# First loads, decay coefficients, selection copies and load order rearranged in an eight-core transformer kernel

## The edit

Three small loads (angles, gates, decay) are issued from ScalarE's queue rather than SyncE's. ScalarE takes the decay's exponential ahead of the norm's square. VectorE no longer waits for GpSimd's first decay step in the middle of the angle steps. GpSimd's selection copies fill both pairs in one instruction (7 rather than 14), and the decay steps are split into two groups placed otherwise between them. `rope` and `qkscale` are loaded ahead of the packing DMAs, and the later weight loads change places. `S_WIDE` goes from 28 to 24, matmuls of `keep_warm` are added, the selection matmuls of the keys are reordered, and `ATT` is filled anew. `DIRECT_PIECES` is empty before and after, so that all maxima travel by DMA in both.

```diff
--- before.py
+++ after.py
@@ -78,8 +78,8 @@
 MAX_PIECES = [(0, 1), (1, 1), (2, 2), (4, 2), (6, 1), (7, 1)]
 DIRECT_PIECES = ()
 PV_BANK, MISC_BANK = 6, 7
-S_WIDE, ST_NARROW = 28, 34
-S_WARM = (2, 2, 2, 2, 2, 2, 1, 1, 1)
+S_WIDE, ST_NARROW = 24, 34
+S_WARM = (2,) * 9
 
 
 def s_bank(slot):
@@ ATT: the planned places of the steps @@
...
-    "values": (1904, 2082, 2234, 2397, 2686, 3073, 3151, 3230, 3373, 3509, 3587, 3667, 3973, 4072, 4150, 4186),
...
+    "values": (1713, 1858, 2016, 2141, 2563, 2944, 3020, 3091, 3234, 3370, 3446, 3523, 3819, 3919, 3995, 4028),
...
-    "normalize": (2684, 3798, 3985, 4402)}
...
+    "normalize": (2618, 3651, 3793, 4243)}
@@ -404,7 +404,7 @@
         y_out = sem("y_out")
 
         N_FRONT, N_MATS, N_MASKS, N_LAYER = 16, 16, 48, 16 * (3 + 6 * LAYERS)
-        N_PICKS = 5 + 7 * PICKED + 2 * PICKED
+        N_PICKS = 5 + 7 + 2 * PICKED
         N_FILLS = 9
         N_TABLES = 6 * LAYERS
         N_PACKED = 16 * (12 + 8)
@@ -506,11 +506,8 @@
         def _(sp):
             sp.dma_start(xT[:], d["x"]).then_inc(x_in, 16)
             sp.dma_start(center, d["center"]).then_inc(front_in, 16)
-            sp.dma_start(angle_in[:, 0:3], d["angle"][:, TOK:TOK + 3]).then_inc(angle_loaded, 16)
-            sp.dma_start(angle_in[:, 3:5], d["angle"][:, 0:2]).then_inc(angle_loaded, 16)
             sp.dma_start(mats[:, 6:8], d["mats"][:, 5:7]).then_inc(ident_in, 16)
             sp.dma_start(mats[:, 1:6], d["mats"][:, 0:5]).then_inc(mats_in, 16)
-            sp.dma_start(dec_in[:], d["decay"][:, TOK:TOK + 5]).then_inc(dec_loaded, 16)
             for par in range(2):
                 sp.dma_start(causal_in[rows_of(par)],
                              d["masks"][:, 0:2, :].rearrange("(h r) s q -> r h s q", h=2)).then_inc(causal_loaded, 16)
@@ -534,6 +531,8 @@
             for dst, name in ((b2[:], "b2"), (ln_gb[:], "ln_gb"), (b1[:], "b1")):
                 sp.dma_start(dst, d[name]).then_inc(layer_in, 16)
             load_attention(0)
+            sp.dma_start(rope[:], d["rope"]).then_inc(rope_in, 16)
+            sp.dma_start(qkscale[:], d["qkscale"]).then_inc(rope_in, 16)
 
             sp.wait_ge(a_filled, 2)
             sp.wait_ge(dec_filled, 2)
@@ -560,12 +559,9 @@
                     sp.dma_start((qS if first < PICKED else qP)[extra_rows(par, EXTRA_Q, MAX_DIM), first:first + n, :],
                                  mT[3 * n * par:3 * n * (par + 1), i % 2, :]).then_inc(a_max_in[i], 16)
                 if i == 1:
+                    load_mlp(1)
+                if i == 2:
                     load_attention(1)
-                if i == 2:
-                    sp.dma_start(rope[:], d["rope"]).then_inc(rope_in, 16)
-                    sp.dma_start(qkscale[:], d["qkscale"]).then_inc(rope_in, 16)
-                if i == 3:
-                    load_mlp(1)
 
             for j, (_, half) in enumerate(JOBS):
                 t0 = HT * half
@@ -621,6 +617,9 @@
                 pool.wait_ge(gate_exp, 2)
                 pool.tensor_scalar(dec[:, 2:3], dec[:, 1:2], 1.0, None, ALU.add).then_inc(dec_steps, 1)
                 pool.tensor_tensor(dec[:, 9:10], dec[:, 0:1], dec_in[:, 2:3], ALU.mult).then_inc(dec_steps, 1)
+
+            def decay_parts():
+
                 pool.wait_ge(gate_steps, 3)
                 pool.wait_ge(dec_steps, 2)
                 pool.tensor_tensor(dec[:, 4:5], dec[:, 9:10], dec[:, 3:4], ALU.mult).then_inc(dec_steps, 1)
@@ -633,14 +632,15 @@
                     pool.wait_ge(dec_steps, 5 + 3 * m)
                     pool.tensor_tensor(left, src, prod_m, ALU.add).then_inc(dec_steps, 1)
 
+            decay_coefficients()
+            by_pair = ident.rearrange("p (b n) -> p n b", n=PAIRS)[:, 0:PICKED]
             for side, p3, slots in ((0, 0, slice(0, 3)), (0, 1, slice(3, 5)), (0, 2, slice(5, 6)),
                                     (1, 0, slice(0, 4, 3)), (1, 0, slice(5, 6)), (1, 1, slice(1, 5, 3)), (1, 2, slice(2, 3))):
-                for pair in range(PICKED):
-                    into = pick[:, side, p3, pair, :].rearrange("p (b z) -> p b z", z=SLOTS)[:, :, slots]
-                    source = ident[:, pair:P:PAIRS].unsqueeze(2).broadcast_to([P, P // SLOTS, into.shape[2]])
-                    pool.tensor_copy(into, source).then_inc(picks_made, 1)
-                if side == 0 and p3 == 2:
-                    decay_coefficients()
+                into = pick[:, side, p3].rearrange("p n (b z) -> p n b z", z=SLOTS)[:, :, :, slots]
+                source = by_pair.unsqueeze(3).broadcast_to([P, PICKED, P // SLOTS, into.shape[3]])
+                pool.tensor_copy(into, source).then_inc(picks_made, 1)
+                if side == 1 and slots == slice(0, 4, 3):
+                    decay_parts()
             for side, slot, top in ((0, EXTRA_K, DEC_ROWS // 2), (1, EXTRA_Q, 0)):
                 for pair in range(PICKED):
                     into = pick_dec[0:DEC_ROWS, side, pair, :].rearrange("p (a d z) -> p a d z", a=2, z=SLOTS)
@@ -716,14 +716,17 @@
                 act.wait_ge(ln_log, n + 1)
                 act.activation(rstd[:, cols], lnv[:, cols], ACT.Exp, scale=-0.5).then_inc(ln_rstd, 1)
 
+            act.dma_start(angle_in[:, 0:3], d["angle"][:, TOK:TOK + 3]).then_inc(angle_loaded, 16)
+            act.dma_start(angle_in[:, 3:5], d["angle"][:, 0:2]).then_inc(angle_loaded, 16)
+            act.dma_start(dec_in[:], d["decay"][:, TOK:TOK + 5]).then_inc(dec_loaded, 16)
             act.preload_act_table_set(LOG_EXP)
             act.wait_ge(angle_loaded, 32)
             act.activation(gate[:, 0:1], angle_in[:, 0:1], ACT.Exp, scale=-1.0).then_inc(gate_exp, 1)
+            act.wait_ge(dec_loaded, 16)
+            act.activation(dec[:, 0:2], dec_in[:, 0:2], ACT.Exp, scale=-1.0).then_inc(gate_exp, 1)
             ln_square(LN_ATT)
             act.wait_ge(fills, 2)
             ln_rsqrt(LN_ATT)
-            act.wait_ge(dec_loaded, 16)
-            act.activation(dec[:, 0:2], dec_in[:, 0:2], ACT.Exp, scale=-1.0).then_inc(gate_exp, 1)
 
             act.wait_ge(angle_steps, 6)
             act.activation(a_sin[:], theta[:, 3, :], ACT.Sin, scale=angle_in[:, 1:2]).then_inc(angle_sin, 1)
@@ -925,11 +928,11 @@
             dve.tensor_scalar(turns, turns, big, None, ALU.subtract).then_inc(steps, 1)
             dve.wait_ge(steps, 3)
             dve.scalar_tensor_tensor(rem, turns, -two_pi_hi, angle, ALU.mult, ALU.add).then_inc(steps, 1)
+            dve.wait_ge(steps, 4)
+            dve.scalar_tensor_tensor(rem, turns, -(TWO_PI - two_pi_hi), rem, ALU.mult, ALU.add).then_inc(steps, 1)
             ln_scale(LN_ATT, xn)
             dve.wait_ge(dec_steps, 1)
             dve.reciprocal(dec[:, 3:4], dec[:, 2:3]).then_inc(gate_steps, 1)
-            dve.wait_ge(steps, 4)
-            dve.scalar_tensor_tensor(rem, turns, -(TWO_PI - two_pi_hi), rem, ALU.mult, ALU.add).then_inc(steps, 1)
             dve.wait_ge(steps, 5)
             dve.tensor_scalar(wrapped, rem, half_turn, -half_turn, ALU.min, ALU.max).then_inc(steps, 1)
             dve.wait_ge(steps, 6)
@@ -1137,7 +1140,7 @@
                 last = pe.matmul(ps[:, 6, P * t:P * t + P], xn[:, P * t:P * t + P], awv, start=True, stop=True)
             last.then_inc(a_proj, 1)
 
-            keep_warm(2)
+            keep_warm(3)
             pe.wait_ge(picks_made, N_PICKS)
 
             def pick_part(side, pair, p3, half=0, n=1):
@@ -1158,17 +1161,18 @@
             pe.wait_ge(a_prod, 4)
             pick_part(0, 1, 0)
             pick_decay(0, 1)
-            keep_warm(2)
+            keep_warm(5)
             for pair in range(PICKED):
                 pick_part(0, pair, 1)
-            keep_warm(1)
-            for pair in range(PICKED):
-                for half in range(len(PICK_BANKS[1, pair])):
-                    pick_part(1, pair, 0, half, n=2)
-                    pick_decay(1, pair, half)
+            keep_warm(3)
+            for half in range(2):
+                pick_part(1, 0, 0, half, n=2)
+                pick_decay(1, 0, half)
             for pair in range(PICKED):
                 pick_part(0, pair, 2).then_inc(a_picked, 1)
-            keep_warm(2)
+            pick_part(1, 1, 0, n=2)
+            pick_decay(1, 1)
+            keep_warm(3)
             for half in range(2):
                 pick_part(1, 0, 1, half, n=2 + half)
                 pick_part(1, 0, 2, half, n=2 + half).then_inc(a_picked, 1)
```

More of the change, by code:

```diff
@@ L105 @@
 ATT = {
[L106 to L110, removed]
-    "values": (1904, 2082, 2234, 2397, 2686, 3073, 3151, 3230, 3373, 3509, 3587, 3667, 3973, 4072, 4150, 4186),
-    "out": (2540, 3724, 3911, 4328),
@@ L113 @@
[L113 to L120, removed]
@@ L121 @@
-    "normalize": (2684, 3798, 3985, 4402)}
+    "scores": (104, 176, 267, 393, 515, 642, 733, 855, 1013, 1149, 1232, 1367, 1488, 1677, 1813, 1980, 2115, 2232,
+      2387, 2537, 2692, 2843),
+    "turn_max": (610, 949, 1583, 2276, 2737, 3146),
```

(12 more changed lines are left out.)

## The program it belongs to

```python
x = x + _L0_attn_ref(_layernorm(x), Wqkv, Wo, log_xi, pi_gate_logit, e_gate_logit)
x = x + _L0_ffn_ref(_layernorm(x), ...)

# in _L0_attn_ref
theta = pos[:, None] * pi_inv_freq[None, :] * sigmoid(pi_gate_logit)[:, None, None]
q_rot, k_rot = _rotate(q, cos(theta), sin(theta)), _rotate(k, cos(theta), sin(theta))
scores = q_rot @ k_rot.T / sqrt(8)
scores = scores - abs(i - j) / exp(log_xi) * sigmoid(e_gate_logit)     # the decay
scores = where(causal, scores, -inf)
return (softmax(scores) @ v) @ Wo.T
```

## The kernel as it stood

| what | before |
|---|---|
| median of 3 runs (lowest to highest) | 184.49 us (183.75 to 184.97) |
| the profiled execution: its time, its span | 185.08 us, 183.0 us |
| spans of the eight cores | 180.6 to 183.0 us |
| granted TensorE clock of core 0, of core 5 | 0.981, 1.000 |
| TensorE matmul busy | 167.7 us (92%) |
| VectorE busy | 125.8 us (69%) |
| ScalarE busy | 117.4 us (64%) |
| GpSimd busy | 55.9 us (31%) |

### Profiler output for the unedited kernel

One profiled execution on the slowest core, in us unless ns is written; L12 is line 12 of the kernel. 1 busy time (PEld: TensorE's weight loads), 2 busy tenths in 40 slices (PEclk: granted clock), 3 DMA queues, 4 the chain that ended last, 5 costly groups with the idle time before them and its releaser, 6 DMA issues.

```text
span 183.0 us, 4358 instructions; the slowest of 8 cores (180.6 to 183.0 us)
## 1 busy us (share of the span) xinstructions
PE 167.7 (92%) x1694; PEld 114.0 (62%) x1694; DVE 125.8 (69%) x273; ACT 117.4 (64%) x226; POOL 55.9 (31%) x111
## 2 busy tenths in 40 slices
PE   7894999888999989998999999999997998999994
PEld 7553676552554558567566677656774585767882
DVE  6749769996771212399899687898577995885042
ACT  2338641581889945465766579866996568795363
POOL 8999002110117700077016800048200275000000
PEclk9999699996999999999999999999999999999999
DMA  3682466064040000004000030000310000301000
GB/s 83 176 175 85 128 176 177 20 215 150 1 121 1 5 0 4 0 0 116 4 0 0 4 87 5 0 0 2 78 42 4 0 0 0 91 0 36 0 0 29
DMA packets 7908, 9.21 MB, mean 50 GB/s; under 512 B 1590, under 2 KB 6224, under 8 KB 7888
## 3 DMA queue, kind: packets, MB, share of 16 engines
q1 hardware_dynamic: 7888, 8.94, 18.5%
HBM read 4.99 MB, written 0.26 MB: 29 GB/s over the span
## 4 chain that ended last, share of the span: by engine, by line
PE 56%; DVE 17%; ACT 16%; POOL 7%; issue 3%; ACTq 0%; POOLq 0%
PE ps L1105 8%; PE ps L1418 7%; PE ps L1122 6%; DVE negm L985 6%; PE ps L1290 5%; PE ps L1352 4%; PE ps L1374 4%; PE ps L1398 3%; PE ps L1197 2%; PE ps L1462 2%; PE ps L1147 2%; PE ps L1264 2%; PE ps L1404 2%; PE ps L1428 2%; DVE pT L1070 1%
## 5 line engine op out<-in xcount | busy, mean ns | idle before, releaser
L691 POOL TENSOR_TENSOR pT<-pT 128x512 f32<-128x512 f32 x16 | 20.3, 1272 | 62.0 <-DVE pT L1070 57.3
L1122 PE MATMUL ps<-mean_w 128*128 128x128 f32 x182 | 27.9, 297 | 1.3 <-POOL mean_w L589 1.0
L1122 PEld LDWEIGHTS ps<-mean_w 128*128 128x128 f32 x182 | 25.6, 207 | 5.0 <-issue 2.5
L985 DVE TENSOR_REDUCE negm<-ps 128x1 f32<-128x384 f32 (+3 forms) x56 | 23.9, 493 | 3.0 <-PE ps L1203 2.8
L794 ACT ACTIVATE pT<-ps 128x512 f32<-128x512 f32 x40 | 21.5, 597 | 6.7 <-PE ps L1274 6.3
L1105 PE MATMUL ps<-mats,pT 128*128 128x128 f32 x160 | 25.2, 281 | 0.3 <-DVE pT L1022 0.2
L1105 PEld LDWEIGHTS ps<-mats,pT 128*128 128x128 f32 x160 | 17.6, 141 | 9.3 <-ACT pT L884 2.6
L1418 PE MATMUL ps<-wqkv,hT 128*128 128x512 f32 x32 | 17.1, 620 | 1.5 <-ACT hT L826 1.0
L857 ACT ACTIVATE pT<-ps 128x512 f32<-128x512 f32 x16 | 9.6, 598 | 7.0 <-PE ps L1418 6.9
L1058 DVE TENSOR_REDUCE ss<-pT 128x8 f32<-128x512 f32 x16 | 10.9, 679 | 3.8 <-ACT pT L857 3.8
L1352 PEld LDWEIGHTS ps<-v_cross,pT 128*64 128x64 f32 x128 | 8.6, 137 | 7.2 <-ACT pT L889 4.7
(11 more groups left out here) (165 smaller groups left out, 333.9 us busy)
## 6 DMA issues: line engine op xcount, KB each, us to landing
v_cross<-v_own SPq DMA_DIRECT2D x6, 260.0 KB, 3.5
wqkv<-in_wqkv SPq DMA_DIRECT2D x2, 512.0 KB
qP<-part SPq DMA_DIRECT2D x6, 128.0 KB
kP<-part SPq DMA_DIRECT2D x6, 128.0 KB
w<-in_w SPq DMA_DIRECT2D x2, 341.0 KB
wqkv<-in_wqkv SPq DMA_DIRECT2D x2, 256.0 KB
wo<-in_wo SPq DMA_DIRECT2D x2, 256.0 KB
rope<-in_rope SPq DMA_DIRECT2D x1, 512.0 KB, 3.6
```

The source lines that it names most:

```text
L691: pool.tensor_tensor(r[:, u, :], t1[:, u % 2, :], t2[:, u % 2, :], ALU.add).then_inc(f_rope, 1)
L985: dve.tensor_reduce(negm[:, t, par, pair:pair + 1], bank[:, off:off + P * (t + 1)], AX.X, ALU.max, negate=True).then_inc(a_max, 1)
L1122: pe.matmul(ps[:, bank, 0:P], mean_w[:], mean_w[:], start=True, stop=True)
```

## Measured

The edit saved 1.0% of the run time.

The changed kernel takes 183.64 us (median of 13 runs, 182.41 to 183.99); the kernel before, run beside it, takes 185.40 us (13 runs). The ratio is 0.9897 with a 95% interval of 0.9877 to 0.9918: 1.9 us less at 185.4 us. The profiled run took 183.77 us, with a span of 182.2 us on its slowest core, core 6.

The account below looks back on a forecast made before the run. The prediction placed the effect in the front stage and first attention, with the first selection matmul waiting for GpSimd's selection copies. Its terms, -1.3 - 1.5 + 0.3 = -2.5 us, gave 182.0 us, between 179.9 and 184.3 us.

Parts of the forecast that it names:

- The wait for the angle inputs goes away: Front stage: VectorE loses 1.13 us until angle inputs and ScalarE's gate are ready; loads on a second queue remove most.
- The wait for GpSimd's decay step goes away, and the sine starts 3 us earlier: Front stage: VectorE's 2.27 us wait at the decay gate's reciprocal mostly goes; with the angle-input wait, about 3 us.
- Seven double copies take 1.3 us instead of 2.33: GpSimd's selection copies in the front: fourteen copies of pick take 2.33 us, seven double ones may take about 1.3.
- The first selection matmul comes 1.3 us earlier: TensorE's first selection matmul, at 17.91 us behind GpSimd's copies ending at 17.57, comes 1.3 us earlier.
- That time reaches the end one for one: From the first selection matmul to the kernel's end: its 1.3 us enters the sum in full, as -1.3 us.
- The value products gain 1.5 us, a wait of 0.78 and a slow first group of 1.82 instead of 1.06 us: First attention: fewer score tiles in the bank end the wait earlier, TensorE may not slow; 0.78 + 0.76, rounded to 1.5.
- The ten added matmuls cost 0.3 us: Ten more keep_warm matmuls on TensorE: some run in idle time, 0.3 us counted as lost.
- The other side, rope loaded early holding up the packed pairs: Rope ahead of packing DMAs delays packed pairs, added matmuls delay first scores: about 1.7 us added, 186.2 us; over 1% slower 0.09.

## Looking back

### Why the prediction was right in sum, and where its steps missed

The main cause of the gain is TensorE's clock in the selection stage. Before the change TensorE idled 2.0 to 3.0 us ahead of its first selection matmul, and on seven of eight cores its granted clock then fell to half for about 3.4 us (by the granted clock of three stretches on core 1), so that the first scores came at 24.1 to 24.5 us instead of 23.1. With ten unread matmuls put into that idle stretch and nothing else changed, the kernel took 0.9925 of before (interval 0.9893 to 0.9958); the whole change took 0.9897 (0.9877 to 0.9918). On cores that keep their clock the change is worth next to nothing, 180.6 to 180.5 us in the median. What it removes is the first of two losses: before, 69 of 296 cores had a mean clock of 0.985 or lower. The slowest core of the profiled run was one of these; it lost its clock at the selections and again at the value products. After, none of 104 was that low.

The prediction named 182.0 us with a range that held the 183.64 us, and a gain of 2.5 us where 1.9 us was measured. (It counted from 184.49 us, the median of three runs; run beside the change, the kernel before took 185.40 us.) Its steps:

- **The wait for the angle inputs goes away.** Right: VectorE's first gate step began at 5.06 us with no wait, where it had waited 1.13 us and begun at 6.27.
- **The wait for GpSimd's decay step goes away, and the sine starts 3 us earlier.** Missed by half: GpSimd comes to the decay step at 11.21 us, since its fills and constants lie ahead of it, and before it came at 12.10. Only one angle step was moved ahead of VectorE's wait; the wait itself still stands in the middle of the angle steps. It took 1.66 us on the traced core, and the sine began at 11.98 instead of 13.59 us, 1.6 us earlier.
- **Seven double copies take 1.3 us instead of 2.33.** Wrong: they took 2.36 us. Five of the seven ran as the estimate had it: 0.32 to 0.33 us each, begun 0.17 to 0.20 us apart, whether they filled 32 or 64 elements in each partition (the fourteen single ones took 0.25 us each, begun about 0.16 us apart, for 16 as for 48 elements). At that pace all seven would have taken about 1.3 us, by an estimate from these intervals. The first two took 0.60 and 0.84 us, and the next began only 0.49 and 0.70 us behind them. These two ran beside two of VectorE's angle steps. On one core of the kernel without the seven matmuls added at the selections those steps came later, and there the first two copies took 0.32 us each, and the fourth, beside the first of those steps, took 0.60. So the step missed is probably an overlap with VectorE; no run was made to show it.
- **The first selection matmul comes 1.3 us earlier.** Mis-sized: 0.7 us, from 17.77 to 17.02 us in the median of eight cores. GpSimd's copies did end 1.3 us earlier (16.26 against 17.57 us), by shorter decay steps and shorter decay copies; but they were not what ended the wait, and had not been before: the prediction's own row names ScalarE there. Its copy of the query's first part ended at 17.77 us before, behind a product of VectorE's, and at 16.88 us after, where it stands behind a copy that waits 1.61 us for GpSimd's last decay step.
- **That time reaches the end one for one.** Wrong: seven of the added matmuls stand among the selections or just ahead of them and took 0.8 us of it back on a core at full clock (first scores at 22.63 us with them, 21.83 without). What reached the end was what the prediction didn't count at this place, the clock.
- **The value products gain 1.5 us, a wait of 0.78 and a slow first group of 1.82 instead of 1.06 us.** The wait went, but the gain did not follow: with the new schedule alone the kernel took 0.9994 of before (0.9956 to 1.0032), and the layers began 48.78 us behind the first scores as they did with the old one. The slow group was a clock loss too, and of the profiled run of before only core 0 had it, the slowest of the eight, whose rows the page shows; the other seven took 1.06 or 1.07 us there. A term read off one core was taken for a term of the kernel.
- **The ten added matmuls cost 0.3 us.** Mis-sized on a core at full clock: the seven around the selections alone cost 0.8 us there. On the slowest core they may pay for themselves: without them 25 of 72 cores lost their clock, with them 18 of 104.
- **The other side, rope loaded early holding up the packed pairs.** It did not happen: on the traced core TensorE's first scores from packed pairs came 7.0 us behind the first scores (31.70 - 24.70), as before (31.26 - 24.27).

So the sum came out near by luck: two terms that were too large stood for one that was missing, the clock at the selections. The two halves of the change meet at the same thing: the rearrangement alone (no added matmuls, old schedule) took 0.9949 of before; it shortens the idle stretch only to 1.0 to 2.1 us, and 31 of 72 cores still lost their clock; the filled stretch with the new schedule and no rearrangement took 0.9890 (0.9840 to 0.9941), as much as all of the change.

Left open: the time exceeds the slowest core's span by 1.5 us after and by 2.4 us in the median before, so half of the gain lies outside the spans. That excess fell to 1.8 us with the filled stretch alone, so most of it goes with the clock or with what sets it; what it consists of, the traces don't show. A part of about 0.25 us goes with the rearrangement: the smallest excess was 1.49 to 1.51 us in each of the four kernels that have it and 1.74 to 1.80 us in each of the four that don't. Whether the new schedule makes the clock loss at the value products rarer was not isolated either; alone it left as many cores at 0.985 or lower as before, 17 of 72 against 69 of 296.

### What to carry to other kernels

Look at the granted clock of every core before reading the chain of waits: when the time is that of the slowest of eight, a clock loss that strikes a core now and then is paid in nearly every run, and the slowest core's rows show it as if it were work. Price an idle stretch of TensorE not only by its length but by the half-speed stretch behind it (here 1.2 us at the first scores), and try filling it with unread matmuls up to the awaited event before shortening what it waits for. Price copies on GpSimd one by one, from the single instructions of the trace and not from a merged row, and look at what VectorE runs beside them.

### What the runs showed of the hardware

The clock fell after TensorE had resumed work, not while it idled. On core 1 before, it idled from 15.17 to 17.84 us, ran its first selection matmuls 0.22 us apart, and only from 19.69 us on took 1.03 us for a pair that takes 0.60 at full speed. Equal idle time did not give equal results: 2.07 us left core 5 of the kernel before at full clock and took it from core 7 of the rearranged kernel without added matmuls. In the profiled runs of the changed kernel the cores that idled 0.8 to 1.2 us kept their clock at the selections, and the two that idled 1.84 and 2.06 us lost it.

Earlier was not better for those two: their projections had begun at 9.95 us, on the six others at 10.55 to 10.68. On core 0 VectorE took 1.05 and 1.10 us for two angle steps that took 0.59 and 0.69 us on core 6, and the change puts the second of them ahead of the norm's last step. (A third step took 0.69 against 0.97 us.) So its projections came 0.60 us later, and its first selection matmul 0.41 us earlier; its idle stretch was 1.05 rather than 2.06 us, and it kept its clock. That the shorter stretch is why it did is likely by the filled stretch, not shown on this core.

In three places a GpSimd instruction that overlapped one of VectorE's angle steps, on tiles in SBUF, took far longer than its like and ended just behind that step. Before, a decay step took 0.65 us instead of 0.19 and ended at 14.33 us, VectorE's step at 14.28. In the changed kernel the second double copy took 0.84 us instead of 0.32 and ended at 12.86 us, VectorE's step at 12.67. On a core of the kernel without the seven matmuls VectorE's same step ran from 12.15 to 12.84 us; there no copy took more than 0.60 us, but the decay step behind the copies took 0.72 instead of 0.19 us and ended at 12.89. Beside a step of VectorE's that read from PSUM, from 12.74 to 13.43 us, two copies took 0.32 us each. No run was made to isolate this.
